# Attention block, one core: scores from float32 Q and K in place of three float32r products

## The diff under test

Q and K are held once, as float32. A score block is one float32 matmul for each head, where it was three float32r products that accumulate. ScalarE's copies of the high parts of Q and K go, and VectorE copies the side bank to Q or K where it subtracted the high part from it. The feed-forward block's high and low parts, which shared Q's tile, get a tile of their own. The rest of the order of work stays.

```diff
--- before
+++ after
@@ tiles
-        Qs = sb("Qs", [P, 2, N], F32R)
-        K1 = sb("K1", [P, 2, N], F32R)
+        Qs = sb("Qs", [P, N])
+        K1 = sb("K1", [P, N])
+        XT_parts = sb("XT_parts", [P, 2, 2, CH], F32R)
...
@@ TensorE: score
                 for jt, q, col, width in blocks:
-                    for n, (kp, qp) in enumerate(PRODUCTS):
-                        for a in range(2):
-                            rows = slice(DH * a, DH * (a + 1))
-                            last = pe.matmul(S(u % G)[:, a, col:col + width], K1[rows, kp, P * jt:P * (jt + 1)],
-                                             Qs[rows, qp, CH * c + q:CH * c + q + width],
-                                             start=(n == 0), stop=(n == len(PRODUCTS) - 1))
+                    for a in range(2):
+                        rows = slice(DH * a, DH * (a + 1))
+                        last = pe.matmul(S(u % G)[:, a, col:col + width], K1[rows, P * jt:P * (jt + 1)],
+                                         Qs[rows, CH * c + q:CH * c + q + width], start=True, stop=True)
                 last.then_inc(scored, 1)
...
@@ ScalarE: the copies of the high parts
-            def high(i, jobs, base, pair, first=False):
...
-                if not first:
-                    last_use = first_unit[c] + G if kind == "K" else last_unit[c] + 1
-                    act.wait_ge(scored, (pair - 1) * UNITS + last_use)
-                act.copy((K1 if kind == "K" else Qs)[:, HIGH, cols], side(i, first)).then_inc(high_copied, 1)
...
@@ ScalarE: group
-                if between is not None:
-                    between()
...
@@ VectorE
-            def low(bank, c, T, copied):
-
-                cols = slice(CH * c, CH * (c + 1))
-                if copied is None:
-                    step(dve.tensor_copy(T[:, HIGH, cols], bank))
-                else:
-                    dve.wait_ge(high_copied, copied)
-                return dve.tensor_tensor(T[:, LOW, cols], bank, T[:, HIGH, cols].bitcast(F32), ALU.subtract)
...
-                    low(bank, c, K1, copied).then_inc(side_taken, 1)
+                    dve.tensor_copy(K1[:, cols], bank).then_inc(side_taken, 1)
...
-                    low(bank, c, Qs, copied).then_inc(side_taken, 1)
+                    dve.tensor_copy(Qs[:, cols], bank).then_inc(side_taken, 1)
```

More of the change, by code:

```diff
@@ L114, in bass_macaron_block @@
     HALVES = (slice(0, DH), slice(DH, P))
-    PRODUCTS = ((LOW, HIGH), (HIGH, HIGH), (HIGH, LOW))
-    SCALAR_HIGH = [i for i, e in enumerate(FIRST_JOBS) if e[1:3] in (("K", 3), ("Q", 3), ("K", 2), ("Q", 2), ("Q", 1))]
-    BODY_HIGH = [i for i, e in enumerate(JOBS) if e[1] in "KQ"]
     LAST_HIGH = [i for i, e in enumerate(LAST_JOBS) if e[0] == END and e[1] == "xt"]
-    NH = len(BODY_HIGH)
     NJ, NFJ, NLJ = len(JOBS), len(FIRST_JOBS), len(LAST_JOBS)
@@ L131, in chain_before @@
         return sum(CHAIN.get(e[1], 0) for e in jobs[:i])
[L133 to L139, removed]
     NC, NFC = chain_before(JOBS, NJ), chain_before(FIRST_JOBS, NFJ)
@@ L293, in XT @@
         def XT(k, r, part):
-            return Qs[:, part, cols_of(3 - r % 2 if k else r % 2)]
+            return XT_parts[:, r % 2, part, :]
         def FFN_XN(k, r):
@@ L683, in normalise_xa, with last_high @@
                 ins.then_inc(xa_ready, 1)
-            def high(i, jobs, base, pair, first=False):
[L687 to L694, removed]
-                if not first:
-                    last_use = first_unit[c] + G if kind == "K" else last_unit[c] + 1
-                    act.wait_ge(scored, (pair - 1) * UNITS + last_use)
-                act.copy((K1 if kind == "K" else Qs)[:, HIGH, cols], side(i, first)).then_inc(high_copied, 1)
[L700 to L706, removed]
+            def last_high(c):
+                i = job_no(LAST_JOBS, "xt", c)
+                act.wait_ge(side_done, LAST_BASE + i + 1)
+                if rank[c] >= 2:
+                    act.wait_ge(up_done, FT * (CHUNKS + rank[c] - 1))
+                act.copy(XT(1, rank[c], HIGH), tail_side(i)).then_inc(high_copied, 1)
             act.dma_start(w_up_nat[:, :, :], w_up.rearrange("(t p) d -> p t d", p=P)).then_inc(w_up_loaded, 16)
@@ L741, in _ @@
             gelus(0, 3)
-            first_high("K", 3)
-            first_high("Q", 3)
             normalise_xa(1)
@@ L784, in runs, with group @@
                 return (0, 1), (1, 1), (2, 1)
-            def group(pair, g, between=None, fresh=False):
+            def group(pair, g, fresh=False):
                 u = G * g
@@ L797, in group, with round_of @@
                     exps(pair, u + k, n, fresh)
[L799 to L804, removed]
+            def round_of(pair, g, jobs, first=False):
                 if not first:
@@ L808, in round_of @@
                 if g + 1 < GROUPS or jobs is not LAST_JOBS:
-                    group(pair + (g + 1) // GROUPS, (g + 1) % GROUPS, high_part_of, first)
+                    group(pair + (g + 1) // GROUPS, (g + 1) % GROUPS, first)
             def save_o(pair, g):
@@ L817, in save_o @@
                         act.copy(O_out[:, rank[c] % 2, :], O_BANK).then_inc(o_saved, 1)
-            group(0, 0, lambda: first_high("K", 2), fresh=True)
+            group(0, 0, fresh=True)
             for g in range(ROT):
-                round_of(0, g, FIRST_JOBS, 0, True)
+                round_of(0, g, FIRST_JOBS, True)
             with act.Fori(0, PAIRS - 1) as p:
                 for g in range(ROT, ROT + GROUPS):
-                    round_of(p, g, JOBS, p * NJ + NFJ)
+                    round_of(p, g, JOBS)
             for g in range(ROT, GROUPS):
-                round_of(PAIRS - 1, g, LAST_JOBS, LAST_BASE)
+                round_of(PAIRS - 1, g, LAST_JOBS)
             gelus(1, 0)
             squares(1, 0)
-            last_high("xt", 2)
+            last_high(2)
             gelus(1, 1)
             squares(1, 1)
-            last_high("xt", 1)
+            last_high(1)
             gelus(1, 2)
             squares(1, 2)
-            last_high("xt", 0)
+            last_high(0)
             gelus(1, 3)
@@ L1029, in normalise_xa, with take @@
                 scale_tokens(XA(r), r, ln_scale).then_inc(xa_ready, 1)
-            def low(bank, c, T, copied):
-                cols = slice(CH * c, CH * (c + 1))
-                if copied is None:
-                    step(dve.tensor_copy(T[:, HIGH, cols], bank))
-                else:
-                    dve.wait_ge(high_copied, copied)
-                return dve.tensor_tensor(T[:, LOW, cols], bank, T[:, HIGH, cols].bitcast(F32), ALU.subtract)
             def last_use(pair, units):
                 return (pair - 1) * UNITS + units
-            def take(i, base, entry, pair, chain, copied=None, first=False, tail=False):
+            def take(i, base, entry, pair, chain, first=False, tail=False):
                 _, kind, c, _ = entry
@@ L1070, in take @@
                 elif kind == "xt":
-                    if copied is None:
+                    if i not in LAST_HIGH:
                         step(dve.tensor_copy(XT(1, rank[c], HIGH), bank))
                     else:
-                        dve.wait_ge(high_copied, copied)
+                        dve.wait_ge(high_copied, LAST_HIGH.index(i) + 1)
                     dve.tensor_tensor(XT(1, rank[c], LOW), bank, XT(1, rank[c], HIGH).bitcast(F32),
@@ L1122, in add_probs, with takes_at, round_of @@
                         dve.tensor_tensor(total, total, new, ALU.add).then_inc(summed, 1)
-            def takes_at(place, pair, jobs, base, chain, highs, first=False):
+            def takes_at(place, pair, jobs, base, chain, first=False):
                 for i, e in enumerate(jobs):
                     if e[0] == place:
-                        copied = high_count(jobs, i, highs) if e[1] in "KQ" else None
-                        take(i, base, e, pair + 1 if e[3] else pair, chain + chain_before(jobs, i), copied, first)
-            def round_of(pair, g, jobs, base, chain, highs, order, first=False):
+                        take(i, base, e, pair + 1 if e[3] else pair, chain + chain_before(jobs, i), first)
+            def round_of(pair, g, jobs, base, chain, order, first=False):
                 for what in order:
                     if what in "AB":
-                        takes_at(2 * g + "AB".index(what), pair, jobs, base, chain, highs, first)
+                        takes_at(2 * g + "AB".index(what), pair, jobs, base, chain, first)
                     else:
@@ L1140, in first_take @@
                 i = job_no(FIRST_JOBS, kind, c)
-                take(i, 0, FIRST_JOBS[i], 0, chain_before(FIRST_JOBS, i), high_count(FIRST_JOBS, i, 0), first=True)
+                take(i, 0, FIRST_JOBS[i], 0, chain_before(FIRST_JOBS, i), first=True)
             def last_take(kind, c):
@@ L1145, in last_take @@
                 take(i, LAST_BASE, LAST_JOBS[i], PAIRS - 1, (PAIRS - 1) * NC + NFC + chain_before(LAST_JOBS, i),
```

(12 more changed lines are left out.)

## The computation

```python
x = x + 0.5 * ffn(layernorm(x), w_up, w_down)          # ternary weights, gelu
q, k, v = (einsum('bnd,fd->bnf', layernorm(x), W) for W in (Wq, Wk, Wv))   # 16 heads of 64
sim = einsum('bhid,bhjd->bhij', q, k) * 64 ** -0.5
sim = 50.0 * tanh(sim / 50.0)
attn = softmax(where(causal, sim, lowest))
x = x + einsum('bnf,df->bnd', einsum('bhij,bhjd->bhid', attn, v), Wo)
x = x + 0.5 * ffn(layernorm(x), w_up, w_down)
```

## Baseline

| | before |
|---|---|
| median of 3 runs | 714.68 us (714.62 to 714.83) |
| profiled execution | 715.3 us, span 713.6 us |
| TensorE matmul busy | 690.7 us (97%), 4786 records |
| TensorE weight load busy | 378.5 us (53%) |
| ScalarE busy | 600.0 us (84%) |
| VectorE busy | 579.2 us (81%) |
| GpSimd busy | 172.8 us (24%) |
| mean granted clock of TensorE | 0.993 |

### One profiled run, no edit

The page is one execution under the profiler, slowest core; times in us unless marked ns, Lnnn a source line. Parts: engine busy times, 40 slices in busy tenths (PEclk is TensorE's granted clock), DMA queues, the critical chain, the costliest instruction groups (busy, mean ns, idle before and its releaser), DMA issues. The chain is left out here.

```text
span 713.6 us, 13990 instructions
## 1 busy us (share of the span) xinstructions
PE 690.7 (97%) x4786; PEld 378.5 (53%) x4786; DVE 579.2 (81%) x882; ACT 600.0 (84%) x524; POOL 172.8 (24%) x143
## 2 busy tenths in 40 slices
PE   8988999999999999999999999999999999999997
PEld 7864445454554455454545455445545454544577
DVE  6977787988789678978798878967897879889885
ACT  5775888889888998889888988899888998899752
POOL 2322131411212211313141121221131314115221
PEclk9999999999999999999999999999999999999989
DMA  3000000000000000000000000000000000000001
GB/s 104 12 2 0 1 16 2 1 2 15 0 0 0 4 11 0 0 4 11 0 0 0 15 0 0 0 4 11 0 0 4 0 0 0 0 1 0 1 9 52
DMA packets 9526, 5.01 MB, mean 7 GB/s; under 512 B 672, under 2 KB 9376, under 8 KB 9504
## 3 DMA queue, kind: packets, MB, share of 16 engines
q1 hardware_dynamic: 8832, 4.20, 2.1%
q10 hardware_dynamic: 672, 0.52, 0.2%
HBM read 3.67 MB, written 1.05 MB: 7 GB/s over the span
## 5 line engine op out<-in xcount | busy, mean ns | idle before, releaser
L1122 DVE TENSOR_TENSOR psums<-psums,probs 128x1024 f32<-128x1024 f32 (+3 forms) x268 | 294.7, 1100 | 30.5 <-ACT probs L776 21.4
L755 ACT ACTIVATE clamped<-psum 128x2048 f32<-128x2048 f32 (+2 forms) x200 | 262.6, 1337 | 59.8 <-PE psum L522 56.4
L776 ACT ACTIVATE probs<-clamped 128x3072 f32<-128x3072 f32 (+3 forms) x136 | 256.0, 1917 | 11.0 <-ACT clamped L755 8.7
L544 PE MATMUL psum<-probs,V 128*64 128x512 f32 (+3 forms) x1280 | 251.7, 529 | 4.1 <-DVE V L1061 2.5
L522 PE MATMUL psum<-Qs,K 64*128 64x512 f32 (+3 forms) x1920 | 221.2, 373 | 0.0
L522 PEld LDWEIGHTS psum<-Qs,K 64*128 64x128 f32 x1920 | 161.7, 185 | 65.9 <-issue 35.4
L881 POOL TENSOR_TENSOR probs<-probs,causal 128x256 f32<-128x256 f32 (+1 forms) x96 | 104.7, 1116 | 300.9 <-ACT probs L776 300.9
L544 PEld LDWEIGHTS psum<-probs,V 128*64 128x64 f32 x1280 | 89.1, 137 | 157.4 <-issue 146.2
L888 POOL TENSOR_TENSOR psums<-psums,probs 128x1024 f32<-128x1024 f32 x16 | 38.2, 2385 | 166.2 <-DVE psums L1122 166.2
L441 PE MATMUL psum<-xaT,WT 128*64 128x512 f32 x256 | 68.7, 616 | 0.9 <-DVE xaT L1066 0.9
L1120 DVE COPY psums<-probs 128x1024 f32<-128x1024 f32 x31 | 38.9, 1254 | 11.3 <-POOL probs L881 11.1
(11 more groups left out here) (111 smaller groups left out, 432.7 us busy)
## 6 DMA issues: line engine op xcount, KB each, us to landing
X<-in_L_attn_x_dram SPq DMA_DIRECT2D x4, 256.0 KB, 5.2
out_dram<-X SPq DMA_DIRECT2D x4, 256.0 KB, 2.3
raw_qkv<-in_L_attn_Wq_dram SPq DMA_DIRECT2D x8, 64.0 KB, 1.8
raw_qkv<-in_L_attn_Wk_dram SPq DMA_DIRECT2D x8, 64.0 KB, 1.9
raw_qkv<-in_L_attn_Wv_dram SPq DMA_DIRECT2D x8, 64.0 KB, 1.9
raw_o<-in_L_attn_Wo_dram SPq DMA_DIRECT2D x8, 64.0 KB, 1.9
w_up_nat<-in_L_ffn_w_up_dram ACTq DMA_DIRECT2D x1, 256.0 KB, 3.9
w_dn_nat<-in_L_ffn_w_down_dram ACTq DMA_DIRECT2D x1, 256.0 KB, 4.7
```

The costliest lines, as they stand in the source:

```text
L544: last = pe.matmul(o, V[:, jt, DH * a:DH * (a + 1)], probs[:, u % PBUF, a, col:col + width], start=first, stop=last_one)
L755: act.activation(clamped[:, u % CBUF:u % CBUF + n, :, off:CH], banks[:, :, :, off:CH], ACT.Tanh, scale=SCALE / SOFTCLAMP).then_inc(clamp_d ...
L776: act.activation(probs[:, u % PBUF:u % PBUF + n, :, off:CH], clamped[:, u % CBUF:u % CBUF + n, :, off:CH], ACT.Exp, scale=SOFTCLAMP).then_ ...
L1122: dve.tensor_tensor(total, total, new, ALU.add).then_inc(summed, 1)
```

## Expected

The prediction took TensorE to bound the kernel: 714.7 + 20 (longer score slots) - 3 (seams between matmul kinds) - 3 (output projection waits) = 729 us, range 717 to 758.

## Timing with the edit

The edit cost 4.0% of the run time.

| | before | after |
|---|---|---|
| median | 714.75 us (714.62 to 714.87, 4 runs) | 742.19 us (741.61 to 745.53, 4 runs) |
| ratio after / before | | 1.0396 (1.0372 to 1.0419) |
| span of the profiled execution | 713.6 us | 740.7 us |
| TensorE matmul busy | 690.7 us, 4786 records | 724.1 us, 4146 records |
| ScalarE busy | 600.0 us | 569.7 us |

The change costs 27.4 us. It takes 30 us of work from ScalarE and 10 us from VectorE, and 640 records from TensorE, and the time still rises.

The account below looks back on a forecast made before the run.

Parts of the forecast that it names:

- its three terms: On TensorE's stream: 20 us more for score slots, 3 us back for seams, 3 us back for output projection waits.
- Direction and bound: TensorE bounds the steady state, busy 79.12 of 80 us; shorter ScalarE work alone buys nothing; slower given 0.85.
- The price of the score slots: Score slots on TensorE: 26.6 us for a pair of heads become 29.1, or 213 us become 233, 20 us more.
- a cost on every pair of records: Score slots: float32 on half the rows may keep a cost for each pair of records, up to 760 us.
- A cost of changing between float32 and float32r: Going from a float32 job to scores: less of a seam once scores are float32 too, 3 us back.
- The wait before the output projection: Output projection's 5.1 us of waits for VectorE's low part mostly go, no longer waiting for ScalarE: 3 us back.
- 20 - 6 = 14: Whole kernel: 20 us more in score slots, less 3 us for seams and 3 us for output projection waits.
- the likeliest 729: Whole kernel's predicted time, 729 us, in a range of 717 to 758 us.

## Looking back

### Why the prediction was right in direction, and wrong in the size of its three terms

**The main cause.** The kernel is slower because a score block as one float32 matmul holds TensorE longer than three float32r products do, on an engine that was already busy 99% of the steady state. For two heads and 512 columns the float32 matmul is two steps of 0.43 us, 0.86 us; three float32r products are three steps of about 0.23 us by the starts of their records, 0.69 us (a slot of nine such steps took 2.27 us, 0.2 us of it entry and exit). Over a pair of heads the score slots rose from 26.67 to 31.64 us, 40 us in the eight pairs. With only this changed, and the ScalarE copies and their waits left in, the kernel took 741.71 us against 714.08; the whole change took 742.19 against 714.75.

The Trainium skill, "FP8 and Floating Point Precision", TensorE Precision Notes, states that true float32 takes four passes through the array. The trace is in line with it if a float32r product is one such pass, which no run here shows: a float32 block took 0.86 / 0.23 = 3.7 times a float32r product.

**Direction and bound: right.** The prediction took TensorE's stream as the limit and gave no credit for a lighter ScalarE as such. ScalarE's busy time fell by 30 us while the time rose by 27.4.

**The price of the score slots: half of what it is.** The prediction priced a float32 score slot by the attend slot of the same columns, 2.57 us, and set it against a float32r score slot of 2.27 us: 20 us in all. The float32 score slot measured 2.78 us, and the term 40 us. The step failed because the two slots were not cut alike. The attend slot that it took stands between jobs that use halves of the columns, as attend does, and the weights of its successor are loaded while it still runs. The scores use halves of the rows: no load runs ahead into them or out of them, and each slot is 0.2 us longer than its steps. The 2.27 us held this seam, the 2.57 us did not. Cut alike, it is 2.78 against 2.27 with the seam, or 2.57 against 2.07 without: 0.5 us for each full slot either way. A small matmul put between the units of a slot showed that the seam belongs to the change of halves. Put on halves of the columns, it made each unit of scores 1.06 us, its steps of 0.86 and again 0.20, and the kernel took 824.24 us; on halves of the rows the kernel took 778.38 us, 0.24 us less for each such matmul. The prediction had named a cost on every pair of records as its way to a longer time; the steps are 0.43 us as in attend, and the cost lies at the ends of the slot. The Trainium skill, "TensorEngine Tiling (Array Packing)", Key Properties, states that a change of tiling mode drains TensorE; the trace agrees in that the change costs 0.20 us there and back, but whether a drain or the late load of the weights takes them, no run here shows.

**A cost of changing between float32 and float32r: not found.** The prediction gave back 3 us for seams of this kind. Where it had not waited, the output projection up to the scores took 0.96 us both before, with a change of kinds, and after, without one, and the first records of a slot were longer by about 0.10 us in both. The seam is that of rows and columns, and it stayed.

**The wait before the output projection: right place, wrong reason, and more of it.** The prediction gave 3 us back, since VectorE would no longer wait for ScalarE's copy. About 10 us came back: the attend slots, with their waits, fell by 1.21 us for a pair of heads, 0.90 of it ahead of the output projection and 0.31 ahead of a V job, which the sum had not counted. With the copies left in and float32 scores an attend slot that had waited, 2.98 us, was down to 2.58 us, and the loop's period the same, 81.09 us. Without the copies but with three float32r products the same slot was 2.93 us, and the wait was there. So the longer score slots ended it: they give VectorE the time to empty the bank of the K job before TensorE wants the next job to start. VectorE was late by its own order of work, not by ScalarE: before the change it had waited only 0.5 us in all for ScalarE's copies of K. With three float32r products and no copies it took the K bank behind five running sums of 4.65 us, emptied it at 410.52, and the output projection started at 410.58; with float32 scores the same sums were over in time. This is read from the traces at one of the two places; no run changed that order. The wait ahead of the V job ended with either change, the copies' removal alone or the longer slots alone. With float32r the copies were worth 4.1 us (709.97 against 714.08), about 2.5 of it this wait (8 x 0.31); with float32 no gain from their removal could be seen.

**The sum.** 40 - 10 = 30 us for the forecast 20 - 6 = 14; 27.4 were measured. Of the rest, about 1 us is in the other slots of the loop and some 2 us at the start and end, which were not traced to a cause. The change cost nearly twice what was forecast: the score slots took 20 us more and the change of kinds gave none of its 3 us, while the waits gave 7 us more. That these misses partly cancelled, so that 742.19 us came out nearer to the likeliest 729, is luck.

### What to carry to other kernels

A slot is priced by a row that begins and ends like it: two slots of equal columns differ by their seams, so compare steady steps with steady steps, or whole slots whose neighbours are of the same kind. When the bounding engine's work grows, look for the waits on other engines that the longer slot will cover, for they give back part of the cost; here a quarter of it. Relief for an engine off the path is worth what it ends on the path, and that can be nothing when the same change has already ended the wait. And before a wait is credited to a lighter engine, read what the engine that ends it was doing until then.

### What the runs showed of the hardware

Going from weights on halves of TensorE's columns to weights on halves of its rows and back cost 0.20 us in the float32 score slots (an entry of 0.10, from the first record's 693 ns against 589, and an exit of about the same). A small matmul between the units of a slot cost 0.24 us more on halves of the columns than on halves of the rows. The entry was the same with float32r (496 ns against 390), and a slot of nine float32r steps of 0.23 us took 2.27 us, so that 0.20 us remain there too. In halves of the rows the two heads' float32 steps ran at once, at 0.43 us for 512 columns, as in halves of the columns.
